# Output projection and layer norm of twelve token tiles woven into the last batch's attention turn, a new order of the preparation, and expert weights in two loads

## The chip, the cores and the metric

One core of a Trainium2 chip. The metric is device time in microseconds (us) of one execution. Engines: PE is TensorE (PEld its weight loads), DVE VectorE, ACT ScalarE, POOL GpSimd, SP SyncE, which here only issues DMAs. Granted clock is the share of TensorE's full clock that the throttle lets through; it has two levels here, 1.00 (2.4 GHz) and 0.50 (1.2 GHz).

## The reference, cut to what matters

```
x = x + cross_attention(layernorm(x), ctx)   # x 32 x 56 x 256, ctx 32 x 1500 x 128
x = x + moe_ffn(layernorm(x))                # 1792 tokens, 32 experts, 4 per token
cross_attention: q = ln(x @ Wq + bq); k, v from the first 1484 rows of ctx; k_dca, v_dca from the last 16
   softmax(q k^T) v + softmax(q k_dca^T) v_dca over 16 heads of 16, then @ Wo + bo
moe_ffn: top 4 of softmax(x @ Wr); shared = silu(x @ Wsg) * (x @ Wsu) @ Wsd * sigmoid(x @ Wse)
   per expert, 32 slots: silu(xe @ Wg) * (xe @ Wu) @ Wd, weighted, added to the shared part
```

## The kernel before, in words

The order of work on each engine is written out by hand, one block of code per engine, and semaphores tie them. Three blocks follow each other with a barrier between: attention, shared expert (with output projection, second layer norm and routing), routed experts.

**Attention.** There are 14 tiles of 128 tokens. A preparation of ten steps (`prepare(s)` on each engine) makes the queries of two tiles per step: transposes "T" of normalised x, projection "P", layer norm per head on VectorE, ScalarE and POOL, transposes "B", two products "M0", "M1". Into these steps are put the key units of batches 0 and 1 (`FIRST_KEYS`: turn, head half g, chunk c) and, at `VAR_STEP`, the variances of batch 0's keys, from which VectorE makes 1/std (`newton_step`); SP writes it to DRAM and reads it back spread over partitions (`spread_r`), and `normalise(At(0), 0)` multiplies it into the keys, which the first wide scores need. Before all this, SP loads ctx of batch 0 as y (`load_y`, four blocks of three DMAs), VectorE turns it (`turn_y`), and ScalarE's queue loads x.

Then come the turns b = -1 to 31, twelve slots i each (`iteration`). In a slot TensorE makes wide scores of batch b+1 for the row maxima (`scores_for_max`, line 466), narrow scores of batch b (`scores_for_exp`, line 485), the context product of the slot before (`pv`, line 540), and key or value units of later batches (lines 429, 442). ScalarE takes exponentials (line 708), VectorE the maxima. In the last turn only narrow scores and context products are left. The wide PSUM buffer has two slots, handed round by `WideRing`; the context is stored to `ctxT` by VectorE. `add_bias` on POOL adds bo to x, reloaded when the last queries are taken.

**Shared expert.** TensorE projects all 14 tiles (line 1239), in four parts of up to four tiles; VectorE adds x and takes mean and variance, ScalarE starts 1/std and normalises the rows, TensorE turns them (line 1249), ScalarE copies, TensorE makes the routing logits (line 1256) and then the shared expert (line 1278).

**Routed experts.** Groups of four experts, q = 0 to 7: up product (line 1556), transposes (1563), down product (1573). Each group's weights are six DMAs of 352 KB (`load`), in six buffers; groups 6 and 7 reuse buffers 0 and 1 when `down_done` says that the old weights were used.

## Time and profile before

| | us |
|---|---|
| median of 3 runs (lowest, highest) | 1426.29 (1426.01, 1434.4) |
| the profiled execution: its time, its span | 1428.98, 1427.2 |
| PE busy | 1370.6 (96%) |
| PEld busy | 931.3 (65%) |
| DVE busy | 850.4 (60%) |
| ACT busy | 722.6 (51%) |
| POOL busy | 510.6 (36%) |

Mean granted clock 0.969. A busy PE is not PE at its peak: an instruction at half clock counts as busy for twice the time, so busy time and granted clock are read together.

### The profile page before, as it was taken

The page shows a single profiled execution, that of the slowest core. Times are in us where ns is not written, and L with a number is a line of the kernel's source. Part 1 is how long each engine was busy: PE and PEld are TensorE (multiplying, and loading weights), DVE is VectorE, ACT ScalarE, POOL GpSimd, SP SyncE. Part 2 cuts the span into 40 slices and gives each one's busy share as a digit, 9 for nine tenths or more (in the row PEclk, how much of TensorE's full clock was granted, in tenths as well). Part 3 has the DMA queues.
Part 4 walks back from the last instruction along what each step waited for, and adds up shares of the span by engine and source line. Part 5 has one row for each costly group of instructions (what it writes and reads, how often), then busy time and mean ns, then how long its engine had stood idle before and what let it go on. Part 6 is the DMA issues. An engine that isn't in the chain of part 4 may idle for free. (4 is left out here: it accounts for less than half of the span.)

```text
span 1427.2 us, 65277 instructions
## 1 busy us (share of the span) xinstructions
PE 1370.6 (96%) x29884; PEld 931.3 (65%) x29887; DVE 850.4 (60%) x1405; ACT 722.6 (51%) x1098; POOL 510.6 (36%) x674
## 2 busy tenths in 40 slices
PE   4899999999999999999999999999999898999979
PEld 2526667667676667666766676766776677456438
DVE  6556766766666666776666667666676404611531
ACT  2525666656665666666655666666665423210013
POOL 2334444444444444444444444444443222000000
PEclk9979999999999999999999999999999957999989
DMA  6133333333333333333333333333322109100441
GB/s 132 30 77 93 68 69 68 69 76 77 74 69 70 76 83 81 74 68 69 68 69 74 78 74 69 70 73 82 78 58 54 62 3 265 38 0 0 125 123 53
DMA packets 250385, 104.85 MB, mean 73 GB/s; under 512 B 210240, under 2 KB 241792, under 8 KB 250112
## 3 DMA queue, kind: packets, MB, share of 16 engines
q1 hardware_dynamic: 244730, 96.29, 29.7%
q8 instruction: 236, 3.87, 1.1%
q10 hardware_dynamic: 5382, 4.40, 1.1%
q14 instruction: 37, 0.30, 0.1%
HBM read 95.73 MB, written 4.91 MB: 71 GB/s over the span
## 5 line engine op out<-in xcount | busy, mean ns | idle before, releaser
L708 ACT ACTIVATE a_pt<-score 128x896 f32<-128x896 f32 x384 | 352.6, 918 | 257.8 <-PE score L485 132.9
L485 PE MATMUL score<-a_q_max,a_kT 32*128 32x112 f32 x6144 | 449.5, 285 | 1.5 <-ACT a_pt L708 0.8
L466 PE MATMUL wide<-a_kT,a_q_cur 32*112 32x512 f32 (+1 forms) x1536 | 419.9, 623 | 8.1 <-ACT a_pt L708 6.0
L912 DVE TENSOR_REDUCE a_m_part<-wide 112x2 f32<-112x1024 f32 x256 | 312.6, 1221 | 177.2 <-PE wide L466 172.9
L485 PEld LDWEIGHTS score<-a_q_max,a_kT 32*128 32x128 f32 x6144 | 380.5, 189 | 3.8 <-ACT a_pt L708 3.3
L787 POOL TENSOR_TENSOR a_sq<-kc 128x512 f32<-128x512 f32 x192 | 217.6, 1133 | 348.7 <-ACT kc L722 280.8
L540 PE MATMUL acc<-a_pt,a_v 128*32 128x56 f32 x12288 | 236.6, 218 | 2.0 <-issue 1.9
L466 PEld LDWEIGHTS wide<-a_kT,a_q_cur 32*112 32x112 f32 x1536 | 105.6, 170 | 181.5 <-issue 151.9
L914 DVE TENSOR_REDUCE a_m_part<-wide 112x2 f32<-112x920 f32 x128 | 142.7, 1114 | 124.6 <-PE wide L475 124.6
L540 PEld LDWEIGHTS acc<-a_pt,a_v 128*32 128x32 f32 x12288 | 178.1, 111 | 46.9 <-issue 4.8
L442 PE MATMUL key<-wv,a_yT 128*32 128x256 f32 x3008 | 202.6, 382 | 0.0
L429 PE MATMUL key<-a_yT,wk 128*32 128x512 f32 (+1 forms) x1536 | 198.5, 588 | 3.5 <-DVE a_yT L946 3.5
L735 ACT ACTIVATE a_v<-key 128x512 f32<-128x512 f32 x160 | 95.2, 595 | 79.1 <-PE key L442 79.1
L722 ACT ACTIVATE kc<-key,k_bias 128x512 f32<-128x512 f32 x128 | 87.9, 687 | 70.2 <-PE key L429 70.2
L442 PEld LDWEIGHTS key<-wv,a_yT 128*32 128x32 f32 x3008 | 84.1, 110 | 37.6 <-issue 4.0
L1278 PE MATMUL rest<-s_hT,s_w_sup 128*128 128x512 f32 (+3 forms) x192 | 76.1, 554 | 0.2 <-DVE s_gu L1403 0.2
L795 POOL TENSOR_TENSOR a_kT<-kc,a_r_wide 128x972 f32<-128x972 f32 x32 | 72.8, 2274 | 0.0
L806 POOL TENSOR_TENSOR a_newt<-a_rstd 128x387 f32<-128x387 f32 x32 | 26.6, 832 | 108.9 <-ACT a_rstd L748 108.9
L811 POOL TENSOR_TENSOR a_o_mean<-a_o_turned,a_o_rec 128x128 f32<-128x128 f32 x64 | 25.9, 404 | 108.4 <-DVE a_o_rec L953 108.4
L1278 PEld LDWEIGHTS rest<-s_hT,s_w_sup 128*128 128x128 f32 (+1 forms) x192 | 34.8, 186 | 39.3 <-issue 36.2
L1352 ACT ACTIVATE s_act_g<-rest 128x512 f32<-128x512 f32 (+3 forms) x24 | 13.0, 543 | 88.3 <-PE rest L1278 88.2
L946 DVE STREAM_TRANSPOSE a_yT<-y 128x1536 f32<-128x1536 f32 x32 | 56.6, 1769 | 1.5 <-DMA y<-in_ctx_dram 1.5
(240 smaller groups left out, 1591.4 us busy)
## 6 DMA issues: line engine op xcount, KB each, us to landing
a_r_wide<-a_r_rows SPq DMA_DIRECT2D x256, 175.8 KB
y<-in_ctx_dram SPq DMA_DIRECT2D x128, 184.0 KB
w_up<-in_Wg_dram SPq DMA_DIRECT2D x12, 352.0 KB
w_up<-in_Wu_dram SPq DMA_DIRECT2D x12, 352.0 KB
w_down<-in_Wd_dram SPq DMA_DIRECT2D x12, 352.0 KB
a_r_rows<-a_r SPq DMA_DIRECT2D x96, 23.2 KB, 1.7
y<-in_ctx_dram SPq DMA_DIRECT2D x128, 1.5 KB
y<-in_ctx_dram SPq DMA_DIRECT2D x128, 2.0 KB
```

The source lines that it names most:

```text
L429: m = pe.matmul(key[r, 0:whole], sh.wk[:, 0, g, r], w[:, 0:whole], start=True, stop=True)
L442: m = pe.matmul(key[32 * ct:32 * ct + 32, (t % 2) * D:(t % 2 + 1) * D], yT[n.b % 3][:, t * 128 + 32 * ct:t * 128 + 32 * ct + 32], sh.wv[dc ...
L466: m = pe.matmul(ps[0:PR, j % 2, 0:w], q_cur[n.par][r, g, :], kT[n.par][g][r, c * BANK:c * BANK + w], start=True, stop=True)
L485: m = pe.matmul(score[:, j % 2, k * PR:(k + 1) * PR], kT[it.par][g][r, t * 128:(t + 1) * 128], q_max[g][r, 0, :], start=True, stop=(t < KT ...
L540: m = pe.matmul(acc[32 * ct:32 * ct + 32, 64 * h:64 * h + S1], vals[:, t, HV * hd:HV * hd + 32], p[:, ct // 2, k, (ct % 2) * S1:(ct % 2 + ...
L708: act.activation(pt[e % 2][:].rearrange("p j k q -> p j (k q)"), score[:, :, 0:4 * PR], ACT.Exp).then_inc(probs_done, 1)
L722: ins = act.activation(dst, key[:], ACT.Identity, bias=sh.k_bias[:, 0, g:g + 1])
L735: ins = act.activation(dst[:, 2 * k:2 * k + 2], src, ACT.Copy)
L787: pool.tensor_tensor(sq[:, g, c * BANK:(c + 1) * BANK], k, k, ALU.mult).then_inc(squared, 1)
L912: ins = dve.tensor_reduce(m_part[g][0:PR, pairs, c], ps[0:PR], AX.X, ALU.max)
L914: dve.tensor_reduce(m_part[g][0:PR, pairs, c], ps[0:PR, :, 0:LAST], AX.X, ALU.max).then_inc(m_parts, 1)
L1278: m = pe.matmul(rest[0:r, (2 * (s % 2) + k) * 512:(2 * (s % 2) + k) * 512 + w], w_sup[:, c, k, f * 128:f * 128 + r], hT[:, c, n0 * 128:n1 ...
```

## The change

`OutputNorm` is VectorE's part of the layer norm, shared by the two blocks. Six edits. (1) In the last turn, slots 1, 2, 4, 5, 7 and 8 get the output projection of two tiles each (`project_early`), tiles 0 to 11, into the wide PSUM slots that are no longer used; VectorE adds x, takes statistics, does the Newton steps and (for parts 0 and 1) the rows between its context work (`last_turn`), ScalarE starts 1/std after slots 5, 8 and 11 (`output_rstd`). (2) The bias is added one turn earlier. (3) In the shared expert's block only tiles 12 and 13 are projected; part 2's rows are left for its start, turns and routes of parts 0 to 2 come first. (4) The preparation: x's transposes first in a step, two key units in each of steps 0 to 2 and none in 3, 4 and 9, variances at step 4 and not 6, `normalise(At(0), 0)` at step 8 and not behind the loop. (5) Two of the four first y blocks are issued on ScalarE's queue, between x's first and second load. (6) A group's weights are two loads with their own semaphores; in the routed block the up weights of groups 6 and 7 wait for `up_done` of the old group, the down weights for `down_done`, and both groups' up weights are issued first. POOL splits h into two bf16 parts after the last rows, as before.

```diff
+class OutputNorm:
...
+    def statistics(self, k, ps):
+        env, dve, chain = self.env, self.dve, self.chain
+        n0, n1 = PARTS[k]
+        x = env.x[:, n0:n1]
+        chain(dve.tensor_tensor(x, x, ps.rearrange("p (n d) -> p n d", d=D), ALU.add))
+        for n in range(n0, n1):
+            last = dve.bn_stats(env.stats[:, n], env.x[:, n])
+        chain(last)
+        for n in range(n0, n1):
+            last = dve.bn_aggr(env.moments[:, n], env.stats[:, n])
+        chain(last)
+        return dve.tensor_scalar(env.var[:, n0:n1], env.moments[:, n0:n1, 1], EPS_LN, None, ALU.add)
...
+    def rows(self, k):
+        env = self.env
+        for n in range(*PARTS[k]):
+            last = self.dve.tensor_scalar(env.h[:, n], env.x[:, n], env.moments[:, n, 0:1], env.rstd[:, n:n + 1], ALU.subtract, ALU.mult)
...
-        FIRST_KEYS = ((-3, 0, 0), (-3, 0, 1), (-3, 0, 2), (-3, 1, 0), (-2, 1, 1), (-2, 1, 2),
-                      (-2, 0, 0), (-2, 0, 1), (-2, 0, 2), (-2, 1, 0))
-        VAR_STEP = 6
+        FIRST_KEYS = (((-3, 0, 0), (-3, 0, 1)), ((-3, 0, 2), (-3, 1, 0)), ((-2, 1, 1), (-2, 1, 2)), (), (),
+                      ((-2, 0, 0),), ((-2, 0, 1),), ((-2, 0, 2),), ((-2, 1, 0),), ())
+        VAR_STEP, PRODUCT_STEP = 4, 8
...
+        EARLY_AT = {1: (0, (0, 1)), 2: (0, (2, 3)), 4: (1, (4, 5)), 5: (1, (6, 7)), 7: (2, (8, 9)), 8: (2, (10, 11))}
...
+            def project_early(k, tiles):
+                n0 = PARTS[k][0]
+                if tiles[0] == n0 and k < 2:
+                    pe.wait_ge(wide_free[early_slot(k)], D_RING.uses(early_slot(k)))
+                    pe.wait_ge(env.wo_loaded, sh.WO_LOADS)
+                if tiles[0] == n0 and k == 2:
+                    pe.wait_ge(e_var, 1)
+                for n in tiles:
+                    for c in range(2):
+                        m = pe.matmul(early_ps(k)[:, (n - n0) * D:(n - n0 + 1) * D], env.ctxT[:, c, n * 128:(n + 1) * 128], env.wo[:, c],
+                                      start=(c == 0), stop=(c == 1))
...
                         pv(old, 11)
+                    if it.b == B - 1 and i in EARLY_AT:
+                        project_early(*EARLY_AT[i])
...
             for i, (n0, n1) in enumerate(X_LOADS):
                 act.dma_start(qp.x[:, n0:n1], x_rows[:, n0:n1]).then_inc(x_loaded[i], 16)
+                if i == 0:
+                    act.wait_ge(zeroed, 1)
+                    sh.load_y(act, a, 0, range(2, 4))
...
+            def output_rstd(k):
+                n0, n1 = PARTS[k]
+                act.wait_ge(e_var, k + 1)
+                act.activation(env.rstd[:, n0:n1], env.var[:, n0:n1], ACT.Ln).then_inc(e_ln, 1)
+                act.wait_ge(e_ln, k + 1)
+                act.activation(env.rstd[:, n0:n1], env.rstd[:, n0:n1], ACT.Exp, scale=-0.5).then_inc(e_r0, 1)
...
+            def last_turn(it):
+                old = it.plus(-1)
+                take_context(old, 1)
+                add_max(it, it, 1)
+                store_context(old, 1)
+                dve.wait_ge(env.bias_added, len(sh.X_PARTS))
+                early_statistics(0)
+                take_context(it, 0)
+                store_context(it, 0)
+                early_statistics(1)
+                early_newton(0)
+                norm.rows(0)
+                early_statistics(2)
+                early_newton(1)
+                norm.rows(1)
+                take_context(it, 1)
+                early_newton(2)
+                store_context(it, 1)
...
-            for k, (n0, n1) in enumerate(PARTS):
-                for n in range(n0, n1):
+            n0, n1 = PARTS[LAST]
+            for n in range(n0, n1):
...
-            turn(0)
-            for k in range(1, len(PARTS)):
+            for k in range(LAST):
                 turn(k)
-                route(k - 1)
-            m = route(len(PARTS) - 1)
+            for k in range(LAST):
+                route(k)
+            turn(LAST)
+            m = route(LAST)
...
-            sh.load(sp, a, 4)
+            sh.load_up(sp, a, 4)
+            sh.load_down(sp, a, 4)
+            for q in range(len(sh.w_up), QN):
+                sp.wait_ge(up_done, q - len(sh.w_up) + 1)
+                sh.load_up(sp, a, q)
             for q in range(len(sh.w_up), QN):
                 sp.wait_ge(down_done, q - len(sh.w_up) + 1)
-                sh.load(sp, a, q)
+                sh.load_down(sp, a, q)
```

How the instructions stand. TensorE, slots 0 to 2 of the last turn, before (score and acc: narrow scores and context products; m_rows: the maxima turned):

```order
L485 MATMUL score<-a_q_max0,a_kT10 128x112 x8
L540 MATMUL acc<-a_pt0,a_v1 32x56 x16
L485 MATMUL score<-a_q_max0,a_kT10 128x112 x8
L523 MATMUL wide1<-ident,m_rows1 128x112 x2
L540 MATMUL acc<-a_pt1,a_v1 32x56 x16
L485 MATMUL score<-a_q_max0,a_kT10 128x112 x8
L540 MATMUL acc<-a_pt0,a_v1 32x56 x16
L485 MATMUL score<-a_q_max0,a_kT10 128x112 x8
```

and with the change:

```order
L540 MATMUL score<-a_q_max0,a_kT10 128x112 x8
L595 MATMUL acc<-a_pt0,a_v1 32x56 x16
L683 MATMUL wide0<-y,ctxT 128x256 x4
L540 MATMUL score<-a_q_max0,a_kT10 128x112 x8
L578 MATMUL wide1<-ident,m_rows1 128x112 x2
L595 MATMUL acc<-a_pt1,a_v1 32x56 x16
L683 MATMUL wide0<-y,ctxT 128x256 x4
L540 MATMUL score<-a_q_max0,a_kT10 128x112 x8
L595 MATMUL acc<-a_pt0,a_v1 32x56 x16
```

Four matmuls from y and ctxT (Wo lies in y's memory) stand behind the context product of slots 1 and 2.

TensorE, from the barrier to the shared expert, before (wide, rest: the two PSUM halves; y: Wo and the routing weights):

```order
L1239 MATMUL wide<-y,ctxT 128x256 x16
L1239 MATMUL rest<-y,ctxT 128x256 x12
L1249 MATMUL wide<-ident,qt 128x128 x16
L1256 MATMUL rest<-y,s_hT 128x33 x8
L1249 MATMUL rest<-ident,qt 128x128 x8
L1256 MATMUL rest<-y,s_hT 128x33 x8
L1249 MATMUL rest<-ident,qt 128x128 x4
L1256 MATMUL rest<-y,s_hT 128x33 x12
```

and with the change:

```order
L1360 MATMUL rest<-y,ctxT 128x256 x4
L1371 MATMUL wide<-ident,qt 128x128 x16
L1371 MATMUL rest<-ident,qt 128x128 x8
L1378 MATMUL rest<-y,s_hT 128x33 x24
L1371 MATMUL rest<-ident,qt 128x128 x4
L1378 MATMUL rest<-y,s_hT 128x33 x4
```

Of 28 projection matmuls four are left, and the routes of three parts stand in one piece behind the turns.

SP's queue, expert weights of groups 6 and 7, before:

```order
L1130 DMA w_up0<-in_Wg_dram 128x4x176
L1130 DMA w_up0<-in_Wu_dram 128x4x176
L1132 DMA w_down0<-in_Wd_dram 88x4x256
L1130 DMA w_up0<-in_Wg_dram 128x4x176
L1130 DMA w_up0<-in_Wu_dram 128x4x176
L1132 DMA w_down0<-in_Wd_dram 88x4x256
L1130 DMA w_up1<-in_Wg_dram 128x4x176
L1130 DMA w_up1<-in_Wu_dram 128x4x176
L1132 DMA w_down1<-in_Wd_dram 88x4x256
L1130 DMA w_up1<-in_Wg_dram 128x4x176
L1130 DMA w_up1<-in_Wu_dram 128x4x176
L1132 DMA w_down1<-in_Wd_dram 88x4x256
```

and with the change:

```order
L1248 DMA w_up0<-in_Wg_dram 128x4x176
L1248 DMA w_up0<-in_Wu_dram 128x4x176
L1248 DMA w_up0<-in_Wg_dram 128x4x176
L1248 DMA w_up0<-in_Wu_dram 128x4x176
L1248 DMA w_up1<-in_Wg_dram 128x4x176
L1248 DMA w_up1<-in_Wu_dram 128x4x176
L1248 DMA w_up1<-in_Wg_dram 128x4x176
L1248 DMA w_up1<-in_Wu_dram 128x4x176
L1254 DMA w_down0<-in_Wd_dram 88x4x256 x2
L1254 DMA w_down1<-in_Wd_dram 88x4x256 x2
```

The eight up loads now stand ahead of the four down loads.

## Rows read from the trace of the kernel before

**Rows 1.** The page: TensorE's busy share and granted clock, tenths, 40 slices of 35.7 us.
```profile
PE   4899999999999999999999999999999898999979
...
PEclk9979999999999999999999999999999957999989
```

**Rows 2.** Stretches: length, busy (records) PE, PEld, DVE, ACT, POOL; PEclk, DMA share, GB/s.
```profile
8.00:12.00 4.00, 0.00 (x0) 0.00 (x0) 3.81 (x15) 0.00 (x0) 0.00 (x0) 1.00 1.25 263
...
71.00:76.20 5.20, 3.14 (x15) 0.85 (x13) 1.51 (x3) 2.06 (x3) 2.59 (x4) 1.00 0.78 202
...
85.00:90.00 5.00, 5.00 (x30) 1.45 (x32) 3.59 (x3) 0.60 (x1) 5.00 (x6) 0.50 0.13 21
...
1093.00:1110.00 17.00, 13.20 (x414) 11.18 (x408) 10.94 (x17) 7.21 (x10) 3.74 (x6) 1.00 0.45 119
...
1160.00:1173.70 13.70, 13.36 (x246) 11.57 (x244) 0.00 (x0) 3.67 (x4) 2.46 (x1) 0.50 0.01 2
...
1176.30:1184.70 8.40, 8.38 (x32) 7.20 (x33) 3.02 (x10) 1.26 (x1) 0.00 (x0) 0.83 0.91 292
```

**Rows 3.** VectorE in order of time, start: us, us long, what, [idle before].
```profile
19.26 1.78 DVE L946 STREAM_TRANSPOSE a_yT<-y 128x1536 f32<-128x1536 f32 x1 [1.50 <-DMA y<-in_ctx_dram]
```

**Rows 4.** TensorE in order of time, preparation and first turn.
```profile
21.19 1.93 PE L429 MATMUL key<-a_yT,wk 128*32 128x512 f32 x8 [3.47 <-DVE a_yT L946]
...
63.30 1.89 PE L589 MATMUL score<-a_pt,qt 128*128 128x256 f32 x8
...
70.57 0.66 PE L580 MATMUL score<-ident,ctxT 128*128 128x128 f32 x4 [0.57 <-POOL ctxT L867]
...
73.12 1.02 PE L596 MATMUL wide<-a_v,a_q_mat 128*128 128x512 f32 x2
76.22 1.61 PE L466 MATMUL wide<-a_kT,a_q_cur 32*112 32x512 f32 x4 [2.08 <-DVE a_kT L901]
...
95.80 1.03 PE L466 MATMUL wide<-a_kT,a_q_cur 32*112 32x460 f32 x4
```

**Rows 5.** TensorE in order of time, last turn to shared expert.
```profile
1135.26 1.15 PE L485 MATMUL score<-a_q_max,a_kT 32*128 32x112 f32 x16 [0.39 <-ACT a_pt L708]
...
1137.42 1.33 PE L485 MATMUL score<-a_q_max,a_kT 32*128 32x112 f32 x16 [0.39 <-ACT a_pt L708]
...
1159.41 2.05 PE L485 MATMUL score<-a_q_max,a_kT 32*128 32x112 f32 x16
...
1162.48 2.05 PE L485 MATMUL score<-a_q_max,a_kT 32*128 32x112 f32 x16
...
1176.32 8.57 PE L1239 MATMUL wide<-y,ctxT 128*128 128x256 f32 x32 [2.62 <-PEq L259]
1184.72 5.34 PE L1239 MATMUL rest<-y,ctxT 128*128 128x256 f32 x24
1189.90 1.04 PE L1249 MATMUL wide<-ident,qt 128*128 128x128 f32 x8
...
1194.94 2.24 PE L1256 MATMUL rest<-y,s_hT 128*128 128x33 f32 x16
...
1199.94 3.46 PE L1256 MATMUL rest<-y,s_hT 128*128 128x33 f32 x16
...
1209.08 19.53 PE L1278 MATMUL rest<-s_hT,s_w_sup 128*128 128x512 f32 x40
```

**Rows 6.** TensorE in order of time, experts: up products, waits, last down product.
```profile
1358.98 1.41 PE L1556 MATMUL up_ps<-w_up,r_xeT 128*32 128x352 f32 x16
...
1372.07 1.41 PE L1556 MATMUL gather<-ctxT,r_xeT 128*32 128x352 f32 x16
...
1385.22 2.60 PE L1556 MATMUL gather<-w_up,r_xeT 128*32 128x352 f32 x16 [7.07 <-issue]
...
1390.58 1.96 PE L1573 MATMUL down_ps<-w_down,r_guT 88*32 88x256 f32 x16 [0.47 <-ACT r_guT L1621]
```

**Rows 7.** SP's queue in order of time: first load of group 6.
```profile
1364.03 0.37 SPq L1130 DMA_DIRECT2D w_up<-in_Wg_dram  x1
```

More of the change, by code:

```diff
@@ L106, in place, with uses @@
         return n % self.slots, n // self.slots
+    def uses(self, slot):
+        return len(range(slot, sum(len(u) for u in self.units), self.slots))
 class WideRing(Ring):
@@ L142, in __init__ @@
         small = self.y[:].rearrange("p j k -> p (j k)")
-        widths = (E, G * D, D, 2 * (E + 1), 128)
+        widths = (E, G * D, D, 2 * (E + 1), 128, 6 * NT, 2 * NT, NT, NT, NT, NT)
         ends = [sum(widths[:k + 1]) for k in range(len(widths))]
-        self.iota, wo, self.bo, w_route, self.before = (small[:, e - w:e] for e, w in zip(ends, widths))
+        self.iota, wo, self.bo, w_route, self.before, stats, moments, *norm = (small[:, e - w:e] for e, w in zip(ends, widths))
         self.wo = wo.rearrange("p (c n) -> p c n", c=G)
@@ new lines, with __init__, newton @@
+class OutputNorm:
+    def __init__(self, env, dve, chain):
+        self.env, self.dve, self.chain = env, dve, chain
+    def statistics(self, k, ps):
[10 more added lines that the diff above has]
+        return dve.tensor_scalar(env.var[:, n0:n1], env.moments[:, n0:n1, 1], EPS_LN, None, ALU.add)
+    def newton(self, k):
+        env, dve, chain = self.env, self.dve, self.chain
+        n0, n1 = PARTS[k]
+        t, r = env.tmp[:, n0:n1], env.rstd[:, n0:n1]
+        chain(dve.tensor_tensor(t, r, r, ALU.mult))
+        chain(dve.scalar_tensor_tensor(out=t, in0=t, scalar=-0.5, in1=env.var[:, n0:n1], op0=ALU.mult, op1=ALU.mult))
+        return dve.scalar_tensor_tensor(out=r, in0=t, scalar=1.5, in1=r, op0=ALU.add, op1=ALU.mult)
+    def rows(self, k):
+        env = self.env
+        for n in range(*PARTS[k]):
+            last = self.dve.tensor_scalar(env.h[:, n], env.x[:, n], env.moments[:, n, 0:1], env.rstd[:, n:n + 1], ALU.subtract, ALU.mult)
+        return last
@@ L178, with load_y @@
     X_PARTS = ((0, 7), (7, NT))
-    def load_y(self, sp, a, b):
-        for dq in range(4):
+    def load_y(self, sp, a, b, blocks=range(4)):
+        for dq in blocks:
             y, src = self.y[32 * dq:32 * dq + 32], a["ctx"][b, :, 32 * dq:32 * dq + 32]
@@ L832, in iteration @@
                     divide(old, 1)
-                if not scores and context:
-                    add_bias(0)
                 if keys:
@@ L854, in iteration @@
                     place_max(cur, 1)
-                if not scores and context:
+                if it.b == B - 2:
                     add_bias(1)
             def prepare(s):
-                b, g, c = FIRST_KEYS[s]
                 if s == VAR_STEP:
                     square_r0(At(0))
-                squares(At(b), g, c)
+                for b, g, c in FIRST_KEYS[s]:
+                    squares(At(b), g, c)
                 if qp.has(s - 1):
@@ L1107, in sb @@
             return ctx.enter_context(nc.sbuf_tensor(name, shape, dt))
-        sh = FfnShared(env, sb, [ctx.enter_context(nc.semaphore(f"group_loaded{i}")) for i in range(W_BUFS)])
+        sh = FfnShared(env, sb, [[ctx.enter_context(nc.semaphore(f"{n}_loaded{i}")) for i in range(W_BUFS)] for n in ("up", "down")])
         shared_expert(env, sh)
@@ L1123, in __init__, with load_up @@
         self.w_down = [sb(f"w_down{i}", [FH, 2, 4, D]) for i in range(W_BUFS)]
-        self.loaded = loaded
-    def load(self, queue, a, q):
+        self.up_loaded, self.down_loaded = loaded
+    def load_up(self, queue, a, q):
         i, experts = q % len(self.w_up), slice(4 * q, 4 * q + 4)
@@ L1608, in _ @@
         def _(act):
-            sh.load(act, a, 5)
+            sh.load_up(act, a, 5)
+            sh.load_down(act, a, 5)
             for k in range(2):
```

150 lines of the change are left out of this document (85 added, 65 removed).

## The prediction

> **What bounds the kernel now.** I read the page first [rows 1]: TensorE is granted its full clock except in four places, and it is the busy engine nearly throughout. Then the table of stretches [rows 2], where the reader should set the columns PE busy and PEclk side by side. Of 71 to 76.2 us TensorE works 3.14 of 5.20; right after, from 85 to 90, it is busy all the time at 0.50. In the last batch's turn (1160 to 1173.7) it is busy 13.36 of 13.70, also at 0.50, so it is slow work and not much work. Then I read the engines in order of time at the four places that the edits touch: the start [rows 3, 4], the end of the preparation [rows 4], the last turn and the output projection [rows 5], and the last two groups of experts [rows 6, 7]. An fp32 matmul there shows as two records (24 records are 12 matmuls), a transpose as one. Between the first turn and the last no edit changes an instruction, and TensorE's digits are nines there, so what is saved before it moves the end by the same amount.
>
> The sum is made against the profiled execution's 1428.98 us (span 1427.2, 1.8 around it); the runs' median of 1426.29 is 2.7 lower, and I take the difference off that.
>
> **Preparation.** VectorE turns y at 19.26, after 1.50 us of waiting for its loads [rows 3]; TensorE waits 3.47 us and starts the first key unit at 21.19 [rows 4]. Two of four blocks now go out on ScalarE's queue. VectorE has normalised the first pairs only 1.50 us before 19.26, and x's second and third load now queue behind six y loads there, so I take 1.2 of these 1.5 (between 0 and +2 if x comes late). From 8 to 12 us the DMA engines are busy 1.25 of the time, queues overlapping [rows 2]: a second queue adds no engines. The Trainium skill, DMA: Bandwidth & Descriptors, "Issuing engines are not separate DMA queues", says the same: transfers of all queues share the 16 engines and only issue time is saved. By that rule the 1.2 would be near nothing and the total 1.2 less gain.
>
> The key units move forward into steps 0 to 2, the first product with the rstd rows into step 8, ahead of the scores that need it. What goes is part of the wait of 2.08 us before the first wide score at 76.22 [rows 4]; late next is the copy of the last queries, which I put at 0.7 after their matmul. The chain from one projection's end (63.30 + 1.89) to the transposes of its normalised rows (70.57) [rows 4] takes 5.4 us and stays. Behind it: transposes 0.6, ScalarE's copy, put at 0.9 and now in the open since no key unit stands there, the two query products 1.95 (73.12 shows one in 1.02), and 0.7: the first score 9.6 after the last projection, against 11.0 before. Two key units now follow each other through one PSUM bank at the start, +1.1 for the copies between (my estimate; a unit takes 1.93 there). One more unit stands ahead of the last projection (+1.06), one set of transposes ahead of the first unit (-0.66). Sum -1.2 - 1.4 + 1.1 + 1.1 - 0.7 = -1.1; some of the small waits also go: **-1.5**, between -4 and +2.
>
> **The last turn.** Six of twelve slots get four projection matmuls each. At full clock 12 of them take 5.34 us [rows 5], 0.445 each, 1.78 a slot; at the low clock twice that, 0.89 each, 3.56 a slot. A slot without them takes 2.16 at full clock (1135.26 to 1137.42), where TensorE waits on ScalarE's exponentials, and 3.07 at the low one (1159.41 to the next). The turn lasts from 1135.26 to 1173.7 (1176.32 less 2.62), 38.4 us. All at full clock: six slots of 3.4 (1.6 of score and context work plus 1.78) make 20.4, the others with the extra columns and the last context product 14.8, sum 35.2, **-3.2**. All at the low clock: 38.4 + 24 x 0.89 = 59.8, **+21.4**. These are the ends.
> Which it is, rows say in part. The clock stayed at 1.00 over 1093 to 1110 with TensorE busy 13.20 of 17.00, when the wide scores ran beside the narrow ones [rows 2]; it fell some three us into the pure slots (a score block of 1.15 at 1135.26, 1.33 at 1137.42, 2.05 later) of the last turn and stayed low for twelve of them though busy 13.36 of 13.70; and it rose three us into the dense projection (0.83 over 1176.3 to 1184.7 is 2.9 us at half). So slots 0, 1 begin as before and fall; the projection lifts the clock; between blocks lie 4 us of narrow work, which may drop it once more; slots 9 to 11 drop it surely. At the low clock a slot with projection takes 6.6 instead of 3.4, one without 3.07 instead of 2.16. I take the clock low for about 7 us early (3.3 lost), 5 in the middle (2.0) and the last two slots with the context product at the end (2.2): 35.2 + 7.5 = 42.7, **+4.3**. The Trainium skill, TensorE: Matmul & The Clock Gate, "A second HAM failure mode", has the clock swing where the engine idles briefly between groups; the stretch of 1093 to 1110, with 3.8 us of such gaps, does not show it. By that rule alone the gaps of the pure slots would keep the turn at the low clock for most of its length: up to +21.4 in place of +4.3, the sum up to 17.1 higher.
> VectorE takes statistics, Newton steps and rows of three parts, which I put at 5 us each; it is idle for most of this turn, and queued behind its waits are only the context turns of both halves: the second statistics pass ends before the exponentials of slot 9 need ScalarE, the last before the final context product. If that cover fails, 1 to 3 us. The bias add moves on POOL to the turn before, behind a divide, ahead of a max placement that waits for VectorE's last maxima anyway: nothing, at most the 4 us it may delay them.
>
> **Behind the barrier.** From 1176.32 to the shared expert's first matmul at 1209.08 are 32.8 us [rows 5]. Now TensorE has: 4 projection matmuls (1.8 at full clock, 3.6 at the low one), 24 transposes (1.04 per eight at 1189.90: 3.1 or 6.2), 24 routing matmuls (2.24 per eight at 1194.94, 3.46 at the low clock at 1199.94: 6.7 or 10.4), then the last part's turn, copy and route (2.3 or 3.4). Sum 13.9 or 23.6. VectorE's last statistics and ScalarE's copies run beside the transposes and the first routes. It starts low and routing drops the clock, as the same two rows show; the middle: 19.0, **-13.8**, between -9.2 and -18.9. The shared weights are asked for at the barrier and have 19 us instead of 33.
>
> **Experts.** SP issues the twelve loads of groups 6 and 7 from 1364.03 on, after the first down product [rows 7]; TensorE waits 7.07 us for group 7's and ends its last down product at 1390.58 + 1.96 = 1392.5 at the low clock [rows 6]. A new up load waits only for the up product of its buffer, over at 1358.98 + 1.41 = 1360.4, 3.6 us sooner; eight up loads go first, four down loads last. With the same rate all 12 land 3.6 sooner, at 1381.6 instead of 1385.2. Groups run 2.62 us apart (1358.98 to 1372.07, five), so up 7 is due at 1377.3 with two thirds of the bytes (1364.0 + 21.2 x 0.67 - 3.6 = 1374.6) landed, and down 7 at 1381.0: it waits 0.6 and ends at 1382.8, **-9.7**; the first transposes behind run at full clock, another **-0.6**. Between -6.5 (down 6 late too, clock drops) and -11.
>
> Sum: -1.5 + 4.3 - 13.8 - 10.3 = -21.3: 1407.7 as profiled, **1405.0** against the median.
>
> **Rivals.**
> 1. The clock stays up after the preparation. A wide score takes 1.61 at 76.22 and 1.03 again at 95.80; between them the clock is low for about 17 us of busy TensorE [rows 2, 4], worth half of it: -8.4, total -29.7, **1396.6**. For it: the wait of 2.08 shrinks to 0.7. Against: the 2 us wait before the last transposes stays and now stands next to a bare copy of 0.9, so the drop may only come sooner. Chance 0.24.
> 2. The projection lifts the clock for the whole turn: -3.2 in place of +4.3, total -28.8, **1397.5**. The dense stretch at 1176.3 speaks for it, the 4 us of narrow slots between blocks against. 0.15.
> 3. The expert loads do not come in the order of their issue, and group 7's up weights land with the last bytes: only the 3.6 us of the earlier start are won [rows 6]. -1.5 + 4.3 - 13.8 - 3.6 = -14.6, **1411.7**. For it: one set of engines serves all; against: before, group 7's up product alone waited for long (7.07), group 6's hardly, so the loads do come one after another. 0.12.
> 4. Slower: the clock falls at slot 0 and is not lifted until the shared expert. Place: the last turn and the block behind. Price +21.4, and 1.0 for the first slot, which ran at full clock before; the block takes 23.6: -9.2. With -1.5 and -10.3: +1.4, **1427.7**. For it: 12 slots at 0.50 with busy 13.36 of 13.70, and 85 to 90 us with dense key units between scores, also 0.50. It turns the sign when the low clock takes all 24 matmuls of the turn and the whole block. 0.07.
> The forecast itself: 0.42.
>
> **Numbers.** Its own range is 1399 to 1412. The range that leaves out 2 in 10, most of rival 4 and the far ends of 1 and 2: 1394 to 1416. A percent (14.3 us, about what a measurement tells from no change) divides at 1412.0: faster 0.82 (forecast 0.39, rivals 1 and 2, a third of 3), same 0.16, slower 0.02.
>
> **What would show it.** Key unit one at 20.0; first score near 74.7 and the clock column behind it; six projections of four in the last turn, its length 36 to 48 us; 19 us from the barrier to the first shared matmul; the wait before up 7 gone, a short one before down 7. It is wrong if the low clock covers the last turn, if routing waits for copies, or if down products wait more than 3 us.

## The result

The changed kernel takes **1392.45 us** (median of 4 runs, 1391.76 to 1393.69). The kernel before, run beside it, takes 1428.12 (median of 4, 1426.01 to 1434.4). The ratio is 0.9766, with a 95% interval of 0.9737 to 0.9796. The forecast was 1405.0 with a range of 1394 to 1416: the direction is right, and the time is 12.6 us lower than forecast, 1.5 under the low end of the range (as a ratio to 1426.29 that end is 0.9774, inside the measured interval). The profiled execution took 1392.53, span 1390.6, against a span of 1427.2 before: 36.6 us less.

The head of the page of the changed kernel, to be set against [rows 1]:

```profile
span 1390.6 us, 65278 instructions
...
PE 1344.3 (97%) x29884; PEld 913.0 (66%) x29887; DVE 856.2 (62%) x1414; ACT 715.6 (51%) x1086; POOL 511.6 (37%) x674
...
PEclk9999999999999999999999999999999999999999
```

Every digit of the granted clock is a 9 now; the third, two from the last turn to the shared expert and one at the experts were lower. Summed over stretches of 4 us, the clock was low for 89 us before (17 behind the preparation, 41 from the last turn to the projection, 17 from the routing on, 14 at the experts) and for 14 us after.

Where the 36.6 us came from, from the starts of the same operations in both traces (all in us):

| stage | before | after | difference | forecast |
|---|---|---|---|---|
| start of the span to first wide score | 76.2 | 76.6 | +0.4 | -1.5 |
| first wide score to last turn | 1059.0 | 1052.2 | -6.9 | 0 |
| last turn | 38.4 | 36.2 | -2.2 | +4.3 |
| wait at the barrier | 2.6 | 2.7 | +0.1 | 0 |
| barrier to shared expert's first matmul | 32.8 | 15.5 | -17.3 | -13.8 |
| from there to first expert up product | 149.9 | 150.5 | +0.6 | 0 |
| first up product to end of down 7 | 33.6 | 22.7 | -10.9 | -9.7 |
| rest | 34.7 | 34.3 | -0.4 | -0.6 |

The start, TensorE and VectorE of the changed kernel in order of time (start, length, engine, line, tiles, idle before in brackets), answering to [rows 3, 4]:

```profile
12.78 1.73 DVE L1190 BATCH_NORM_STATS2 a_q_stats<-ctxT 128x6 f32<-128x256 f32 x5 [5.64 <-DMA ctxT<-in_x_dram]
...
20.20 1.78 DVE L1033 STREAM_TRANSPOSE a_yT<-y 128x1536 f32<-128x1536 f32 x1
...
22.04 1.94 PE L484 MATMUL key<-a_yT,wk 128*32 128x512 f32 x8 [1.25 <-DVE a_yT L1033]
...
72.20 0.66 PE L635 MATMUL score<-ident,ctxT 128*128 128x128 f32 x4 [0.56 <-POOL ctxT L954]
73.81 1.10 PE L651 MATMUL score<-a_v,a_q_mat 128*128 128x512 f32 x2 [0.96 <-ACT a_v L773]
...
76.61 1.12 PE L521 MATMUL wide<-a_kT,a_q_cur 32*112 32x512 f32 x4 [0.84 <-ACT qt L761]
```

VectorE no longer waits for y, which had landed, but it waited 5.64 us for x before; the first key unit comes 0.85 later than at 21.19. The wait before the first wide score is 0.84 in place of 2.08, and this score takes 1.12 in place of 1.61. The stretch behind it, with the columns of [rows 2]:

```profile
84.00:88.00 4.00, 4.00 (x72) 2.14 (x64) 3.10 (x4) 1.65 (x3) 3.40 (x4) 1.00 0.47 74
```

The last turn as one stretch, then the turn and the block behind the barrier on TensorE, answering to [rows 5]; L540 is a score block, L683 the early projection, L1360 the last part's projection, L1371 the transposes, L1378 the routing, L1401 the shared expert:

```profile
1128.80:1165.00 36.20, 33.57 (x714) 27.75 (x714) 15.45 (x54) 11.90 (x18) 6.22 (x8) 1.00 0.01 3
```

```profile
1130.95 1.15 PE L540 MATMUL score<-a_q_max,a_kT 32*128 32x112 f32 x16 [0.39 <-ACT a_pt L786]
...
1132.56 1.99 PE L683 MATMUL wide<-y,ctxT 128*128 128x256 f32 x8
1134.48 1.15 PE L540 MATMUL score<-a_q_max,a_kT 32*128 32x112 f32 x16
...
1161.91 1.15 PE L540 MATMUL score<-a_q_max,a_kT 32*128 32x112 f32 x16 [0.49 <-ACT a_pt L786]
...
1167.70 3.24 PE L1360 MATMUL rest<-y,ctxT 128*128 128x256 f32 x8 [2.70 <-PEq L304]
1170.73 2.36 PE L1371 MATMUL wide<-ident,qt 128*128 128x128 f32 x16
1172.93 1.04 PE L1371 MATMUL rest<-ident,qt 128*128 128x128 f32 x8
1173.80 6.03 PE L1378 MATMUL rest<-y,s_hT 128*128 128x33 f32 x48
1179.65 1.09 PE L1371 MATMUL rest<-ident,qt 128*128 128x128 f32 x4
1181.43 1.91 PE L1378 MATMUL rest<-y,s_hT 128*128 128x33 f32 x8 [0.69 <-ACT s_hT L1458]
```

All twelve score blocks take 1.15, where two of the four shown of before took 2.05. Behind the barrier TensorE is busy but for 0.69; the block is its own work, and the table of stretches tells at which clock:

```profile
1167.70:1171.00 3.30, 3.30 (x10) 2.60 (x11) 1.41 (x5) 1.24 (x1) 0.00 (x0) 0.58 0.65 201
1171.00:1174.00 3.00, 3.00 (x27) 3.00 (x25) 2.15 (x8) 1.71 (x4) 0.00 (x0) 0.89 1.04 395
1174.00:1177.00 3.00, 3.00 (x29) 3.00 (x28) 0.60 (x4) 2.42 (x4) 1.42 (x1) 1.00 1.14 315
1177.00:1180.00 3.00, 3.00 (x23) 3.00 (x23) 0.00 (x0) 0.00 (x0) 2.92 (x2) 0.75 1.13 334
1180.00:1183.00 3.00, 2.31 (x12) 1.91 (x10) 0.00 (x0) 1.88 (x2) 3.00 (x1) 0.50 0.97 194
```

The last groups of experts and SP's queue, answering to [rows 6, 7] (L1666 up, L1684 down, L1248 an up load, L1254 down loads):

```profile
1351.98 1.41 PE L1666 MATMUL gather<-w_up,r_xeT 128*32 128x352 f32 x16
1353.19 1.08 PE L1684 MATMUL down_ps<-w_down,r_guT 88*32 88x256 f32 x16
...
1355.26 1.09 PE L1684 MATMUL down_ps<-w_down,r_guT 88*32 88x256 f32 x16 [0.60 <-DVE y L1783]
```

```profile
1335.19 0.39 SPq L1248 DMA_DIRECT2D w_up<-in_Wg_dram  x1
...
1342.10 3.58 SPq L1254 DMA_DIRECT2D w_down<-in_Wd_dram  x4
```

The wait of 7.07 us before group 7's up product is gone, and no product waits for a load.

### The profile page after: what moved, and what is told of

It reads as the page before. It is cut to its first block and busy times, and to the rows that moved or that the text cites. A ratio compares the mean times of both kernels' runs of the same rounds, so it can differ in the third digit from the quotient of the medians.

```text
span 1390.6 us, 65278 instructions
## 1 busy us (share of the span) xinstructions
PE 1344.3 (97%) x29884; PEld 913.0 (66%) x29887; DVE 856.2 (62%) x1414; ACT 715.6 (51%) x1086; POOL 511.6 (37%) x674
## 5 line engine op out<-in xcount | busy, mean ns | idle before, releaser
L540 PE MATMUL score<-a_q_max,a_kT 32*128 32x112 f32 x6144 | 440.5, 281 | 2.6 <-ACT a_pt L786 2.6
L540 PEld LDWEIGHTS score<-a_q_max,a_kT 32*128 32x128 f32 x6144 | 372.5, 186 | 5.5 <-ACT a_pt L786 3.5
L595 PE MATMUL acc<-a_pt,a_v 128*32 128x56 f32 x12288 | 232.3, 216 | 2.1 <-issue 1.5
L1001 DVE TENSOR_REDUCE a_m_part<-wide 112x2 f32<-112x920 f32 x128 | 142.6, 1114 | 124.1 <-PE wide L530 124.1
L595 PEld LDWEIGHTS acc<-a_pt,a_v 128*32 128x32 f32 x12288 | 174.6, 110 | 45.8 <-issue 2.3
L1401 PE MATMUL rest<-s_hT,s_w_sup 128*128 128x512 f32 (+3 forms) x192 | 76.8, 559 | 0.2 <-DVE s_gu L1508 0.2
L1401 PEld LDWEIGHTS rest<-s_hT,s_w_sup 128*128 128x128 f32 (+1 forms) x192 | 35.2, 187 | 39.5 <-issue 36.5
```

What stands on the lines that cost most here:

```text
L540: m = pe.matmul(score[:, j % 2, k * PR:(k + 1) * PR], kT[it.par][g][r, t * 128:(t + 1) * 128], q_max[g][r, 0, :], start=True, stop=(t < KT ...
L595: m = pe.matmul(acc[32 * ct:32 * ct + 32, 64 * h:64 * h + S1], vals[:, t, HV * hd:HV * hd + 32], p[:, ct // 2, k, (ct % 2) * S1:(ct % 2 + ...
L1001: dve.tensor_reduce(m_part[g][0:PR, pairs, c], ps[0:PR, :, 0:LAST], AX.X, ALU.max).then_inc(m_parts, 1)
L1401: m = pe.matmul(rest[0:r, (2 * (s % 2) + k) * 512:(2 * (s % 2) + k) * 512 + w], w_sup[:, c, k, f * 128:f * 128 + r], hT[:, c, n0 * 128:n1 ...
```

## The experiments

Stage times of all kernels, from their traces (same operations as above; "low" is the time at the low clock in the whole kernel, summed over stretches of 4 us):

| kernel | first wide score | last turn begins | its length | barrier to shared expert | up 0 to end of down 7 | low | median us |
|---|---|---|---|---|---|---|---|
| before | 76.2 | 1135.3 | 38.4 | 32.8 | 33.6 | 89 | 1428.12 |
| after | 76.6 | 1128.8 | 36.2 | 15.5 | 22.7 | 14 | 1392.45 |
| a_only | 77.1 | 1129.7 | 35.4 | 34.8 | 31.6 | 62 | 1419.99 |
| c_only | 76.1 | 1137.3 | 34.7 | 34.5 | 22.7 | 68 | 1417.92 |
| a_and_c | 77.5 | 1129.3 | 36.5 | 34.8 | 22.7 | 58 | 1412.70 |
| y_on_sp | 75.8 | 1130.5 | 37.8 | 15.6 | 23.5 | 20 | 1394.27 |
| late_product | 76.2 | 1129.2 | 36.2 | 15.9 | 22.7 | 17 | 1394.62 |
| long_wait | 76.9 | 1133.0 | 36.2 | 16.0 | 22.7 | 31 | 1398.11 |
| half_project | 77.3 | 1132.2 | 31.0 | 15.2 | 22.7 | 17 | 1386.89 |
| spread | 77.8 | 1127.9 | 35.2 | 15.9 | 22.7 | 14 | 1391.09 |
| shared_first | 77.7 | 1128.2 | 37.8 | 9.7 | 22.7 | 20 | 1393.36 |

The kernel before, run beside each group, had medians of 1429.97 (a_only, c_only, a_and_c, y_on_sp), 1425.19 (late_product, half_project, shared_first, spread) and 1426.07 (long_wait and the last ones); its single runs lay between 1420.86 and 1434.4, where the clock is low in many places and falls somewhat earlier or later from one execution to the next. So differences of 2 us between groups mean little, and stages of one trace are read beside the medians. Five traces have the changed kernel's code up to the last turn (after, after_again, half_project, spread, shared_first): their first key unit starts between 21.78 and 23.32, their first wide score between 76.6 and 77.8, their last turn between 1127.7 and 1128.8, and at 1132.2 in half_project, where the clock fell for 3.4 us at 1112. A difference smaller than these says nothing about an edit.

**1. The parts alone.** The preparation alone (a_only) and the expert loads alone (c_only) were put on the kernel before, and then both (a_and_c), which is the changed kernel without the early projection and norm:

```diff
# a_only: preparation order, y's blocks on two queues
+        FIRST_KEYS = (((-3, 0, 0), (-3, 0, 1)), ((-3, 0, 2), (-3, 1, 0)), ...
+                    sh.load_y(act, a, 0, range(2, 4))
# c_only: expert loads
+            for q in range(len(sh.w_up), QN):
+                sp.wait_ge(up_done, q - len(sh.w_up) + 1)
+                sh.load_up(sp, a, q)
```

> The kernel before with the new order of the preparation and y on two queues alone. Theory (the order of the preparation is what keeps the clock up behind it): granted clock 1.00 at the first wide scores, first wide score near 76.6 us, last turn begins near 1128.8, gain 6.5 us: about 1420. Rival (the clock behind the preparation falls by chance from run to run, or fell for something elsewhere in the kernel): clock 0.50 for some 17 us behind the first scores, gain within 1 us of nothing.

> The kernel before with the expert loads alone split and given back earlier. Theory (the experts' gain is the loads' own and stands alone): the wait of 7.07 us before group 7's up product goes, from up 0 to the end of down 7 take 22.6 us instead of 33.5, and the whole gains 10.9 us: 1416, all else as before. Rival (the loads of the changed kernel only land in time since the shared expert's end, the gather and the clock there stand differently): a wait of 2 us or more stays, gain 7 or less.

> The changed kernel with the early projection and norm undone: preparation and expert loads new, the last turn and the block behind the barrier as before. Theory (the parts add): last turn 38.4 us at 0.50 for most of it, 32.8 us from the barrier to the shared expert, total 1409 (6.5 + 10.9 under before), so 19.5 us over the changed kernel. Rival (the last turn's clock fell because of what went before it, and the new preparation alone keeps it up): last turn 35 us at 1.00 with no projection in it, some 30 or less, and total under 1403.

Ratios to before: a_only 0.9936 (0.9901 to 0.9971), c_only 0.9917 (0.9881 to 0.9953), a_and_c 0.9887 (0.9854 to 0.992). The stretch behind the preparation in c_only, and in a_only:

```profile
84.00:88.00 4.00, 4.00 (x24) 1.05 (x20) 2.86 (x2) 0.60 (x1) 3.94 (x3) 0.50 0.01 2
```

```profile
84.00:88.00 4.00, 4.00 (x66) 2.12 (x68) 3.10 (x4) 1.20 (x3) 3.92 (x5) 1.00 0.33 52
```

In the same 4 us TensorE does 66 records' work in place of 24 (the work in them is not the same, but the clock column tells the reason). With the new preparation the clock stays up here: the last turn begins 5.5 us earlier. The expert loads gain 10.9 us from up 0 to down 7 in c_only and in a_and_c, as in the changed kernel: this part stands alone, and its rival falls. (With the old loads a_only takes 31.6 us there, so against it the gain is 8.9; the clock was low for 14 us at the experts in the kernel before and for 7 in a_only.) In a_and_c the last turn still falls to the low clock, as in a_only, whose turn is shown here in two stretches:

```profile
1129.70:1137.70 8.00, 6.94 (x201) 5.93 (x202) 1.64 (x7) 3.03 (x4) 5.21 (x5) 1.00 0.02 4
...
1137.70:1165.10 27.40, 26.36 (x483) 22.93 (x470) 0.90 (x3) 7.98 (x9) 4.98 (x4) 0.53 0.01 2
```

Some four slots at the full clock with waits for ScalarE (busy 6.94 of 8.00), then, from 1139.2 on, the low clock for the rest. So the new preparation does not keep up the clock in the last turn. From a_and_c (profiled span 1410.3) to the changed kernel are 19.7 us of span, 19.4 of them in the block behind the barrier (34.8 to 15.5); the turn itself took 36.5 us without the projection and 36.2 with it. These two kernels differ in edits 1, 2 and 3 together. The new order of turns and routes (edit 3) was not run without the early projection, so its share of the 19.4 us is not known.

**2. The start.** All of y on SP's queue again, so that nothing stands before x on ScalarE's:

```diff
-            sh.load_y(sp, a, 0, range(2))
+            sh.load_y(sp, a, 0)
-                if i == 0:
-                    act.wait_ge(zeroed, 1)
-                    sh.load_y(act, a, 0, range(2, 4))
```

> The changed kernel with all four blocks of y issued by SP again, so that x's second and third load are issued before 2.4 us as in the kernel before. Theory (x behind y on ScalarE's queue is what made the start late): statistics of x from 8 us instead of 12.8, first key unit near 21.2 or earlier instead of 22.04, and 1 us less in all: 1391.5. Rival (TensorE's own order of preparation binds, not the start): first key unit earlier, but the first wide score where it was, at 76.6, total unchanged.

x's statistics on VectorE and the first key unit on TensorE, in order of time:

```profile
7.83 1.73 DVE L1187 BATCH_NORM_STATS2 a_q_stats<-ctxT 128x6 f32<-128x256 f32 x5 [1.05 <-DMA ctxT<-in_x_dram]
...
20.76 1.94 PE L484 MATMUL key<-a_yT,wk 128*32 128x512 f32 x8 [1.28 <-DVE a_yT L1030]
```

x's statistics are back at 7.83, the first key unit comes 1.28 earlier than in the changed kernel and the first wide score 0.8 earlier, as the theory has it; both lie ahead of those of all five traces named above. The total is not lower (1394.27). The trace shows what took it: the clock fell for a short while at two places where it had not in the changed kernel (granted 0.58 from 1110 to 1114 and 0.60 from 1134 to 1138), and group 7's down product waited 1.42 us for its load. The first fall came at 1112 in half_project too, whose code up to there is the changed kernel's, so it needs no early start; for the second, chance and the edit are not told apart.

The issues of SP's queue show why y did not come sooner. Here are its y issues in the changed kernel, now two blocks with six loads in all (in the kernel before, four blocks with twelve loads, they ran from 8.59 to 17.30):

```profile
8.19 0.47 SPq L230 DMA_DIRECT2D y<-in_ctx_dram  x1
8.70 2.61 SPq L231 DMA_DIRECT2D y<-in_ctx_dram  x1
...
12.65 3.95 SPq L231 DMA_DIRECT2D y<-in_ctx_dram  x1
16.64 0.35 SPq L232 DMA_DIRECT2D y<-in_ctx_dram  x1
```

Half of the loads take SP as long as all of them did. The first long issue was there before (2.80 us); the second is new: it takes 3.95, where the same issue took 0.66. The Trainium skill, DMA: Bandwidth & Descriptors, "Issuing engines are not separate DMA queues", has only issue time saved by a second engine; here the trace shows not even that saved on SP.

**3. What decides the clock behind the preparation.** First the product of the first keys with their rstd rows goes back behind VectorE's loop (late_product), then also behind four fills of VectorE (long_wait):

```diff
# late_product
-                if s == PRODUCT_STEP:
-                    normalise(At(0), 0)
...
+            normalise(At(0), 0)
             dve.wait_ge(q_full, len(qp.units))
# long_wait: instead of that line, two lines on
             for t in v:
                 dve.memset(t[:, KT - 1], 0.0).then_inc(v_zeroed, 1)
                 dve.memset(t[:, 0:KT - 1, H * HV:VW], 0.0).then_inc(v_zeroed, 1)
+            normalise(At(0), 0)
```

> The changed kernel with the product of the first keys with their rstd rows back behind the preparation's loop on VectorE, so that the first wide score waits for it again. Theory (the wait of about 2 us before the first wide score is what let the clock fall behind the preparation): a wait of 2 us returns, granted clock 0.50 for some 17 us behind it, total 8 to 10 us over the changed kernel. Rival (the clock stayed up for the order of transposes, key units and query products on TensorE, not for this wait): wait of 1 to 2 us, clock 1.00 behind it, total 0.5 to 2 us over the changed kernel.

> The changed kernel with the product of the first keys with their rstd rows behind four fills of VectorE after the loop, so that TensorE waits about 2 us before the first wide score, as in the kernel before, with the new order of everything ahead of it. Theory (the wait just before the first wide score decides on the clock): 0.50 for some 17 us behind it, total 9 us over the changed kernel. Rival (the waits of 1.75 and 1.47 us before the last query products and the others of the old order count as much; without them one wait of 2 us does not bring the clock down): clock 1.00 behind it, total 0.5 to 1.5 us over the changed kernel.

The first wide score of late_product, then of long_wait with the next one:

```profile
76.18 1.11 PE L521 MATMUL wide<-a_kT,a_q_cur 32*112 32x512 f32 x4 [0.84 <-DVE a_kT L988]
```

```profile
76.89 1.11 PE L521 MATMUL wide<-a_kT,a_q_cur 32*112 32x512 f32 x4 [1.81 <-DVE a_kT L988]
...
79.04 2.05 PE L521 MATMUL wide<-a_kT,a_q_cur 32*112 32x512 f32 x4
```

The stretch behind it in late_product, then in long_wait:

```profile
84.00:88.00 4.00, 4.00 (x70) 2.02 (x60) 3.10 (x4) 1.65 (x3) 3.39 (x5) 1.00 0.54 85
```

```profile
84.00:88.00 4.00, 4.00 (x22) 1.05 (x20) 2.91 (x2) 0.60 (x1) 4.00 (x3) 0.50 0.01 2
```

late_product did not bring the wait back, so neither its theory nor its rival was tested. It told something else: the wait is 0.84 as in the changed kernel, so moving the product forward gained nothing, and the shorter wait comes from the rest of the new preparation. Its total of 1394.62 is within the changed kernel's own spread. In long_wait, which differs from it by about 1 us of waiting at this one place, the clock falls behind the first score and stays down for 14 us. The last turn begins at 1133.0, against 1129.2 in late_product and 1127.7 in the changed kernel run beside it: 1 us of wait and what it set off cost 3.8 to 5.4 in these traces. In the medians it is 2.2 over the changed kernel run beside it (1395.88), which the two intervals do not part, and not the 9 of the theory: the clock was low for 14 us and not 17, and other places differ. The other traces agree with the pair. In eleven of all fourteen the idle time before the first wide score is 0.84 to 0.87 us and the clock is 1.00 from 84 to 88; in the three with 1.81 (long_wait), 2.04 (c_only) and 2.08 us (before) it is 0.50. So this wait decides on the clock here, and the rival, that the older waits ahead of it were needed too, falls; the size was overrated. The Trainium skill, TensorE: Matmul & The Clock Gate, "A second HAM failure mode", has short idle times between groups of matmuls make the clock swing; these traces agree in so far as the clock fell where the idle time was longer, 1.81 against 0.84 us, at one place and not at each group.

**4. How much projection the last turn needs.** One matmul of two is left out for each early tile, so that half of the contraction is missing from the early projection:

```diff
                 for n in tiles:
-                    for c in range(2):
+                    for c in range(1):
```

> The changed kernel with one matmul of two left out for each of the twelve early projected tiles (the second half of the contraction is missing from the projection): 12 dense matmuls in the last turn instead of 24. Theory (the dense matmuls keep the clock up in the last turn, and half as many do not do it everywhere): the clock falls to 0.50 for 7 us or more of the turn, its length 33 us or more although 5.3 us of work at full clock are gone. Rival (the clock stays up since slots with any matmul more have no wait for ScalarE's exponentials): clock 1.00 throughout, turn 36.2 - 5.3 = 31 us.

Its last turn as one stretch, columns as before:

```profile
1132.20:1163.20 31.00, 28.36 (x690) 23.11 (x690) 15.32 (x54) 12.02 (x18) 6.21 (x8) 1.00 0.01 3
```

The theory falls and the rival holds to the tenth: 12 matmuls keep the clock at 1.00 in this turn of 31.0 us as 24 do in one of 36.2. What they have in common is that in six slots of twelve no wait for ScalarE is left. (I did not try fewer, so how few would do stays open.) The lower total of 1386.89 is mostly the work left out.

**5. Places left to fill.** The projection over nine slots (spread), and another order behind the barrier (shared_first):

```diff
# spread
+        EARLY_AT = {1: (0, (0, 1)), 2: (0, (2,)), 3: (0, (3,)), 4: (1, (4, 5)), 5: (1, (6,)), 6: (1, (7,)), 7: (2, (8, 9)), 8: (2, (10,)), 9: (2, (11,))}
# shared_first
-            for k in range(LAST):
-                route(k)
+            route(0)
             turn(LAST)
-            m = route(LAST)
+            pe.wait_ge(loaded, 4 * 16)
+            pe.wait_ge(hT_ready, LAST)
+            up(0)
+            for k in range(1, len(PARTS)):
+                m = route(k)
             m.then_inc(routed, 1)
```

> The changed kernel with the 24 early projection matmuls over nine slots of the last turn instead of six: two tiles in slots 1, 4 and 7, one each in slots 2, 3, 5, 6, 8 and 9, and ScalarE's rstd steps after slots 6, 9 and 11. Theory (the wait for ScalarE's exponentials, some 0.5 us in each slot without projection, is what can still be filled): last turn 36.2 - 3 x 0.5 = 34.7 us at 1.00, total 1 to 1.5 us under the changed kernel. Rival (VectorE's statistics of the third part come later, end behind the last context product, and hold up the barrier or the clock falls in the last slots): last turn 36 to 39 us, total 0 to 3 us over it.

> The changed kernel with TensorE's order behind the barrier changed: the last part's transposes after the first part's routing, then the shared expert's first up product, then the routing of the other parts. Theory (what is left of the block is TensorE's own work at a clock that the narrow routing brings down, and dense work between raises it): the wait of 0.69 us before the last routing goes and about 2 to 4 us at the low clock with it, total 1 to 4 us under the changed kernel. Rival (the routing is only moved behind the first up product, brings the clock down there, and VectorE's choice of experts comes later and makes TensorE wait at the count): total the same or up to 3 us over it.

spread's last turn takes 35.2 us at a clock of 1.00, 1.0 less than the changed kernel's; its four runs lie between 1390.63 and 1391.84, three of them under the changed kernel's lowest of 1391.76 (a later run of the changed kernel took 1391.2). The sign fits the theory; the size is within what groups of runs differ by. In shared_first the block's end is this, TensorE in order of time (L1371 transposes, L1397 shared expert, L1378 routing):

```profile
1177.39 0.66 PE L1371 MATMUL rest<-ident,qt 128*128 128x128 f32 x4
1178.38 3.67 PE L1397 MATMUL rest<-s_hT,s_w_sup 128*128 128x512 f32 x8 [0.34 <-ACT s_hT L1462]
1181.89 4.55 PE L1378 MATMUL rest<-y,s_hT 128*128 128x33 f32 x40
1187.24 3.62 PE L1397 MATMUL rest<-s_hT,s_w_sup 128*128 128x512 f32 x4 [0.80 <-DVE s_logits L1521]
```

Routing after the dense product runs at 0.91 us for 8 records, against 1.00 in the changed kernel and 1.91 in its last part at the low clock. Barrier to gather is 137.1 us instead of 138.7. But the last turn took 37.8: the clock fell at 1160, ahead of anything that the edit touches. The total is the changed kernel's: 0.9768, 0.9728 to 0.9808.

**6. Together, beside the changed kernel.** after_again is the changed kernel; spread_x has spread and x's three loads ahead of y on ScalarE's queue; spread_x_shared has the order of shared_first too:

```diff
-                if i == 0:
+                if i == 2:
                     act.wait_ge(zeroed, 1)
                     sh.load_y(act, a, 0, range(2, 4))
```

> The changed kernel once more, beside the others of this call. 1391 to 1394.5, as before; both theories expect the same.

> The spread projection, and on ScalarE's queue x's three loads ahead of y's last two blocks. Theory (the start waits for x's statistics and for y in turn, and the order x then y gives both early): statistics of x from 8 us, y's last loads issued by 9 us, first key unit near 19.8 instead of 22.04 and first wide score near 74.8 instead of 76.6, total 2 to 3 us under the changed kernel. Rival (what the start gains the clock takes back, as with y on SP: a short stretch at 0.50 of 3.4 us costs 1.7 us wherever one comes): first wide score earlier, total within 1 us of the changed kernel.

> As the last, and the shared expert's first up product ahead of the routing of parts two to four. Theory (10.2 us at the low clock behind the barrier become 3.4, and the clock's fall in the last context products of the run with this order alone was chance): barrier to gather 135 to 136.5 us instead of 138.7, total 2 us under the kernel with the spread projection and x first. Rival (that order brings the clock's fall forward into the last turn, or the later choice of experts holds up the gather): total within 1 us of it.

| kernel | five runs, us | median | ratio to before, interval |
|---|---|---|---|
| after_again | 1391.2 to 1397.9 | 1395.88 | 0.9792 (0.9766 to 0.9817) |
| spread_x | 1390.7 to 1395.7 | 1393.43 | 0.9766 (0.9738 to 0.9793) |
| spread_x_shared | 1389.5 to 1392.8 | 1390.78 | 0.9751 (0.9725 to 0.9777) |

The first up product and the routing behind it in spread_x_shared, TensorE in order of time, and VectorE's transposition of y in spread_x:

```profile
1175.37 3.67 PE L1397 MATMUL rest<-s_hT,s_w_sup 128*128 128x512 f32 x8 [0.34 <-ACT s_hT L1462]
1178.88 4.55 PE L1378 MATMUL rest<-y,s_hT 128*128 128x33 f32 x40
```

```profile
19.40 1.78 DVE L1033 STREAM_TRANSPOSE a_yT<-y 128x1536 f32<-128x1536 f32 x1 [0.55 <-DMA y<-in_ctx_dram]
```

spread_x_shared is faster than both kernels in the medians, by 5.1 us against the changed one; the two intervals still touch, so the sign is likely and the size is not settled. Its shared expert begins 9.4 us behind the barrier, and barrier to gather is 137.0 (expected 135 to 136.5, after_again 138.5). The fall of the clock at 1160 came again (0.53 from 1160 to 1164), as in shared_first and in no other of the traces with the early projection; why, and whether by chance, stays open. Of x first I expected a first key unit at 19.8: it came at 21.23. x's statistics are early there (7.89), but VectorE then waits 1.95 us for the load of the key bias (0.89 in y_on_sp) and normalises x from 17.47 instead of 16.18. Then it waits 0.55 us for y itself, and turns it at 19.40, against 18.93 in y_on_sp and 19.26 in the kernel before. So on two queues y did not land sooner, whichever is issued first; y all on SP's queue had the earliest start (20.76). The first wide score came at 76.8 in spread_x and at 75.7 in spread_x_shared, whose preparation is the same, so no gain can be read from it.

The loads of groups 6 and 7 in their new order but with the old, later release were not tried, so the 10.9 us are not parted between order and release. An estimate from rows: the release came 3.6 us sooner [rows 6], so it alone would have left some 3.5 of the 7.07 us of wait before group 7's up product.

## Why the prediction missed, and where it held

**Preparation, -1.5 forecast, +0.4 measured.** The failed step is "I take 1.2 of these 1.5": x's second and third load, queued behind six y loads, delayed its statistics by 5 us (12.78 against 7.83 in y_on_sp), and the unit came 0.85 later. The bound of 0 to +2 named this case, but the value was taken from the other end; the Trainium skill's rule on issuing engines, cited there, was nearer to what came. Forecast and measured start of the unit are 2.05 us apart; the other terms came out nearly as summed: from the last projection's end (65.58 + 1.89) to the first score 11.0 us became 9.1, against 9.6 forecast, as the chain to the transposes, which was to stay at 5.4, took 4.7. In the other traces of this code the first wide score came up to 1.1 later still.

**The clock behind it, 0 forecast, -6.9 measured.** This was rival 1 (-8.4), at 0.24. The failed step is the argument against it, that "the 2 us wait before the last transposes stays" and only brings the drop sooner. The rows have no such wait: it is 0.57 us at 70.57 before and 0.56 at 72.20 in the changed kernel. The wait that counts stands before the first wide score: with 0.84 us there the clock stays up, with 1.81 (long_wait) it falls. The rival's own reason for (the wait of 2.08 shrinks to 0.7) was the right one.

**Last turn, +4.3 forecast, -2.2 measured.** This was rival 2 (-3.2), at 0.15. The failed step is "slots 0, 1 begin as before and fall": taking the clock low for seven us early, five in the middle and some at the end gave 7.5 us that never came. In the kernels without projection it fell after one slot (before) to five (c_only) and stayed down. With it, it stayed up in six traces of ten; in y_on_sp and spread_x it fell near slot 2 and was back within some 4 us, and in the two kernels with the order of shared_first it fell at 1160, near the turn's end, and stayed down beyond it. half_project shows that even half the matmuls suffice. The full-clock sum itself was 35.2 against 36.2 measured: a slot with projection takes 3.5 to 3.9, not 3.4.

**Behind the barrier, -13.8 forecast, -17.3 measured.** The mechanism was right and the size off: 13.9 at full and 23.6 at the low clock were the ends, the middle (19.0) was taken, and 15.45 measured. The clock came up while the first transposes ran (0.89 from 1171, 1.00 from 1174) and fell only at the end of the routing.

**Experts, -10.3 forecast, -11.3 measured.** Held: 9.7 forecast to down 7's end, 10.9 measured, and 0.4 behind. One thing in it was right for the wrong reason: down 7 does wait 0.6, but for VectorE's chain on the last result, not for its load.

**The numbers.** Rivals 1 and 2 were priced as alternatives, each with the rest of the forecast. Both came true, and no case held the two together: -21.3 - 8.4 - 7.5 = -37.2 would have given 1391.8 as profiled (1392.53 measured) and 1389.1 against the median. That sum of two priced rivals is why the time lies under the range. The 2.7 us that the forecast took off for the median did not carry over: the changed kernel's median of 1392.45 is its profiled time. It is partly luck that the time came so near to the low end: the start (1.9 us worse than forecast) and these 2.7 offset some of what the clock gave beyond the forecast. Rivals 3 and 4 did not occur: no load held up a product (only in y_on_sp one did, for 1.42 us), and in the profiled last turn the clock was 1.00 throughout.

## What to carry to other kernels

Where an engine's clock depends on its idle time, a wait can cost more than its own length: here 1 us more before one score went with a fall of the clock, and the last turn began 3.8 to 5.4 us later. So when an edit shrinks a wait next to a fall of the clock, or fills gaps with dense work, price the clock both ways, and if two such places are independent, give the case in which both turn out well its own chance. And the second queue for y won nothing here and made x late: look first at what then stands behind a load in the queue it is moved to.

## What the runs showed of the hardware

- The score and context work of the last turn stayed at 0.50 from 1139.2 to its end in a_only, though TensorE was busy 26.36 of the 27.40 us from 1137.7; the same slots with projection in six of them stayed at 1.00, busy 33.57 of 36.20. The high busy share did not bring the clock back there.
- Half the projection matmuls did as well as all for the clock of the last turn: 1.00 throughout with 12 (half_project) or 24 in it.
- The idle time before the first wide score told the clock behind it in all fourteen traces: 0.84 to 0.87 us and 1.00, or 1.81 to 2.08 us and 0.50.
- The same kernel's time varied by 6.6 us over five runs (1391.2 to 1397.9) at granted clocks of 0.991 to 0.995; short falls of the clock come at varying places, one of them at the start of the gather (0.62 from 1304 to 1308 in spread_x_shared).
- SP needed 8.8 us to issue six y loads when ScalarE's queue had just issued the other six, and 8.7 us for all twelve before (long issues of 2.61 and 3.95 us, against one of 2.80 and three of 0.66).
